# First transposes on TensorE, x alone on its DMA queue, and other steps for late weights and query units

**Profiler page.** The page is one execution under the profiler, slowest core; times in us unless marked ns, Lnnn a source line. Parts: engine busy times, 40 slices in busy tenths (PEclk is TensorE's granted clock), DMA queues, the critical chain, the costliest instruction groups (busy, mean ns, idle before and its releaser), DMA issues.

```text
span 2325.5 us, 64844 instructions; the slowest of 8 cores (2310.3 to 2325.5 us)
## 1 busy us (share of the span) xinstructions
PE 2168.3 (93%) x25336; PEld 1177.4 (51%) x25336; DVE 1079.3 (46%) x1632; ACT 1416.4 (61%) x1808; POOL 714.1 (31%) x588
## 2 busy tenths in 40 slices
PE   2899999999889999999997999999999799999998
PEld 1466665665444444444444666666555344444443
DVE  5555555654336542433433455555433653343353
ACT  4499998998744443223211999999998554332321
POOL 2555555563212211311226222222210221132122
PEclk9999999999999999999998999999999999999999
DMA  9510113336537640211285111110235673022122
GB/s 226 115 26 19 34 28 78 88 87 143 137 94 189 194 120 31 73 46 46 59 168 116 21 21 28 21 28 12 77 86 185 171 181 116 1 73 68 28 86 82
DMA packets 199143, 197.74 MB, mean 85 GB/s; under 512 B 146753, under 2 KB 156481, under 8 KB 198594
## 3 DMA queue, kind: packets, MB, share of 16 engines
q1 hardware_dynamic: 184786, 159.51, 25.4%
q0 software_dynamic: 13584, 33.57, 8.3%
q10 hardware_dynamic: 480, 0.53, 0.1%
HBM read 128.80 MB, written 50.07 MB: 77 GB/s over the span
## 4 chain that ended last, share of the span: by engine, by line
PE 81%; DVE 5%; issue 3%; DMA 3%; ACT 3%; SPq 3%; POOL 2%; ACTq 0%; DVEq 0%; POOLq 0%
PE ps L396 81%; ACT R L1029 2%; SPq L945 1%; DMA D<-D 1%; DMA R<-x 1%; POOL R L514 1%; SPq L736 1%; DVE nst_b L415 1%; DVE nst_b L416 1%; DMA vpscr<-R 0%; DVE R L1354 0%; DMA sm<-sm 0%; DVE R L1293 0%; POOL R L578 0%; ACT R L1060 0%
## 5 line engine op out<-in xcount | busy, mean ns | idle before, releaser
L396 PE MATMUL ps<-R 64*64 64x512 bf16 (+2 forms) x15456 | 1558.0, 379 | 52.9 <-ACT R L1029 9.7
L1029 ACT ACTIVATE R<-ps 128x1024 bf16<-128x1024 f32 x1024 | 1004.0, 1023 | 145.5 <-PE ps L396 128.2
L396 PEld LDWEIGHTS ps<-R 64*64 64x64 bf16 (+2 forms) x15456 | 732.5, 105 | 697.7 <-issue 213.6
L396 PE MATMUL ps<-R,WQK 64*64 64x512 bf16 (+1 forms) x4032 | 375.2, 386 | 21.9 <-DVE R L1200 12.3
L396 PE MATMUL ps<-WVO,R 64*64 64x256 bf16 (+3 forms) x4368 | 298.5, 298 | 53.2 <-DMA R<-R 46.2
L514 POOL TENSOR_TENSOR R<-R 128x512 bf16<-128x512 f32 x128 | 180.8, 1432 | 451.3 <-DVE R L1163 451.3
L427 ACT ACTIVATE nst_m<-nst_m,sm 128x1 f32<-128x1 f32 x128 | 37.3, 292 | 394.9 <-DVE nst_m L421 394.7
L396 PEld LDWEIGHTS ps<-WVO,R 64*64 64x64 bf16 (+1 forms) x4368 | 180.0, 106 | 155.7 <-issue 74.0
L396 PE MATMUL ps<-R,D 128*128 128x512 bf16 x1024 | 237.0, 385 | 23.0 <-DMA D<-D 13.7
L396 PEld LDWEIGHTS ps<-R,WQK 64*64 64x64 bf16 (+1 forms) x4032 | 162.4, 108 | 128.4 <-issue 38.1
L1215 DVE RECIPROCAL D<-D 128x512 f32<-128x512 f32 x62 | 207.7, 3350 | 5.1
(11 more groups left out here) (111 smaller groups left out, 1287.1 us busy)
## 6 DMA issues: line engine op xcount, KB each, us to landing
R<-x SPq DMA_DIRECT2D x54, 512.0 KB, 5.1
xscr<-R SPq DMA_DIRECT2D x32, 512.0 KB, 3.0
R<-xscr SPq DMA_DIRECT2D x24, 512.0 KB, 4.4
out<-R SPq DMA_DIRECT2D x24, 512.0 KB, 3.4
R<-R SPq DMA_DIRECT2D x256, 32.0 KB, 2.0
WQK<-x SPq DMA_DIRECT2D x10, 512.0 KB, 3.8
x1scr<-WQK SPq DMA_DIRECT2D x10, 512.0 KB, 4.8
R<-x1scr SPq DMA_DIRECT2D x10, 512.0 KB, 4.7
```

The lines of the kernel that those rows point to most:

```text
L396: return t.matmul(out, lhsT, rhs, start=start, stop=stop, skip_group_check=True, **kw)
L1029: sc.activation(out=P(n * 16 + kt), in_=PS[kt % 2][:, :], func=AF.Exp, scale=0.125).then_inc(ex.sem, ex.up((seq, n, kt)))
```

**Timings so far.**

- time, median of 3: 2332.6 us (2326.88 to 2572.44)
- the profiled execution: 2327.07 us, span of its slowest core 2325.5 us
- TensorE busy: 2168.3 us (93%)
- ScalarE busy: 1416.4 us (61%)
- VectorE busy: 1079.3 us (46%)
- GpSimd busy: 714.1 us (31%)
- DMA, mean: 85 GB/s
- granted TensorE clock, mean: 0.982 to 0.988 of full speed on the 8 cores

**Task.**

```python
x = x + attn_a(layernorm(x), w_q, w_k, w_v, w_o)   # 16 heads of 64, rotary q and k, softmax
x = x + ffn(layernorm(x), G1, G2)                  # complex weights, unfolded from two factors
x = x + attn_b(layernorm(x), Wqkv, Wproj)          # one head of 1024, decay mask in blocks of 128
x = x + ffn(layernorm(x), G1, G2)
# x: (16, 2048, 1024) f32
```

**Patch.** Sequence 0's x is transposed by TensorE into PSUM (banks 2 and 3) and copied by VectorE. All x loads are issued in a row. GpSimd does the first part of the angles, VectorE the rest at tiles 10 to 12, ScalarE the sines at tile 12. The scores of a group's first step wait for the key stripes one by one. In sequence 1 three query units of each group are made in steps of that same group, so that steps 24 to 26, empty before, have one each. The v weights have two buffers. Attention b's weights are loaded at other steps, its query weights once instead of twice (three tiles of them are moved within SBUF).

```diff
-        pre = [("v", 0, m) for m in range(8)] + [("k", 0, s) for s in range(4)] + [("q", 0, s) for s in range(4)]
+        pre = [("v", 0, m) for m in range(8)] + [("k", 0, s) for s in range(4)] + [("q", 0, 0)]
...
+        if seq == 0:
+            kq += [("k", g + 1, s) for s in range(4)] + [("q", g + 1, s) for s in range(4)] if g < 3 else []
+            continue
+        kq += [("q", g, s) for s in (1, 2, 3)]
+        if g < 3:
+            kq += [("k", g + 1, 0), ("k", g + 1, 1), ("k", g + 1, 2), ("q", g + 1, 0), ("k", g + 1, 3)]
...
+XT_AT = {0: (0, 1, 2, 3), 1: (4, 5), 3: (6, 7), 4: (8, 9), 6: (10, 11), 7: (12, 13), 8: (14, 15)}
+KQ_AT = [{4: ("k", 2), 9: ("q", 2), 12: ("k", 3), 17: ("q", 3)},
+         {1: ("k", 1), 3: ("q", 1), 9: ("k", 2), 11: ("q", 2), 17: ("k", 3), 19: ("q", 3)}]
+V_AT = {2: 2, 10: 3}
+BK_AT = {5: (0,), 6: (1,), 7: (2,), 8: (3,), 13: (6,), 14: (7,), 18: (4,), 19: (5,)}
+BQ_AT = {16: (0,), 20: (1,), 21: (2,), 24: (5,), 25: (6, 7)}
+BV_AT = {24: (0,), 26: (1,), 27: (2,), 28: (3,), 29: (4,), 30: (5, 6), 31: (7,)}
+WP_AT = {25: (0, 1), 26: (2, 3, 4), 27: (5, 6, 7)}
+WO_AT = [{28: (0, 1), 29: (2, 3), 30: (4, 5), 31: (6, 7)}, {24: (0, 1, 2), 25: (3, 4, 5), 26: (6, 7)}]
...
         def sp_init(sy):
-            for t in range(6):
-                sy.dma_start(out=R1f[...], in_=x_in[0, t * 128:(t + 1) * 128, :])...
+            for t in range(14):
+                sy.dma_start(out=xslot(t), in_=x_in[0, t * 128:(t + 1) * 128, :])...
+            for t in (14, 15):
+                sy.wait_ge(nap.sem, nap.at(("n1", 0, t - 10)))
+                sy.dma_start(out=xslot(t), in_=x_in[0, t * 128:(t + 1) * 128, :])...
-            for t in range(NT):
-                sy.wait_ge(nap.sem, nap.at(("n1", 0, t)))
-                sy.dma_start_transpose(out=R0[...][:, :, t * 128:(t + 1) * 128], in_=P(t))...
-                if t + 6 < NT:
-                    u = t + 6
-                    sy.dma_start(out=R1f[...], in_=x_in[0, u * 128:(u + 1) * 128, :])...
...
+        def pe_x_transpose(t, *tiles):
+            for i in tiles:
+                t.wait_ge(nap.sem, nap.at(("n1", 0, i)))
+                if i >= 2:
+                    t.wait_ge(xt_v.sem, xt_v.at(i - 2))
+                for c in range(8):
+                    r = t.transpose(tbank(i)[:, c, :], P(i)[:, c * 128:(c + 1) * 128], ident)
+                r.then_inc(xt_m.sem, xt_m.up(i))
...
         def dve_n1_first(v):
+            for t in range(NT + 2):
+                if t < NT:
+                    norm_stats(v, ("n1", 0, t), t % 8, xslot(t))
+                    dve_tables(v, t)
+                if t >= 2:
+                    v.wait_ge(xt_m.sem, xt_m.at(t - 2))
+                    v.tensor_copy(out=R0[...][:, :, (t - 2) * 128:(t - 1) * 128], in_=tbank(t))...
...
-                et = n - 24
-                g.dma_start(out=R0[:, et * 1024:(et + 1) * 1024], in_=bqT_d[et])...
-                for u in (2 * (n - 24) + 4, 2 * (n - 24) + 5):
-                    if u < 16:
-                        pool_weight_tile(g, u)
```

More of the change, by code:

```diff
@@ L66, in fill_plan @@
     for n in range(NSTEP):
[L67 to L70, removed]
+        us = [kq[n]] if n < len(kq) else []
+        if n < 24:
+            us.append(("v", n // 8 + 1, n % 8))
         elif seq == 0:
             us = [late[2 * (n - 24)], late[2 * (n - 24) + 1]]
-        elif seq == 1 and n >= 27:
+        elif n >= 27:
             us = [("o", 2 * (n - 27) + w, 0) for w in range(2)]
@@ L212, in stage, with xslot @@
             return R6b[:, o:o + 512]
+        def xslot(t):
+            if t < 4:
+                return R7[:, t * 1024:(t + 1) * 1024]
+            if t < 10 or t >= 14:
+                o = 2048 + (t - 4 if t < 10 else t - 14) * 1024
+                return R1f[:, o:o + 1024]
+            if t == 13:
+                return R2f[:, 7168:8192]
+            o = (0, 1024, 3072)[t - 10]
+            return WVOf[:, o:o + 1024]
+        ident = Db[:, 0:128]
+        identi = D[:, 512:640]
         XS = R6[:, 3072:4096]
@@ L298, in build_nc @@
         tb_v = sig("table_angle")
+        tb_p = sig("table_turns")
+        idn = sig("identity")
+        xt_v = sig("x_transposed_moved")
+        xt_m = sig("x_transposed")
         nst = sig("norm_stats")
@@ L343, in build_nc @@
         ang_in = dsig("ang_in")
-        x_ld = [dsig(f"x_ld{i}") for i in range(6)]
+        x_ld = [dsig(f"x_ld{i}") for i in range(NT)]
         tr1 = [dsig(f"tr1_{i}") for i in range(4)]
@@ L352, in build_nc @@
         wab_ld = [dsig("wab_ld0"), dsig("wab_ld1")]
-        wst_ld = [dsig(f"wst_ld{i}") for i in range(4)]
+        bv_ld = [dsig(f"bv_ld{i}") for i in range(4)]
         x1_st = [dsig(f"x1_st{i}") for i in range(2)]
@@ L357, in build_nc @@
         u_ld = dsig("u_ld")
-        wbq_ld = dsig("wbq_ld")
+        bq_ld = [dsig(f"bq_ld{i}") for i in range(8)]
+        bq_mv = dsig("bq_moved")
         bc_ld = dsig("bc_ld")
@@ L382, in build_nc @@
         plans = [fill_plan(q) for q in range(SEQ)]
[L385 to L387 removed]
+        PRE_BANKS = [[(0, 1), (0, 1), (4, 5), (0, 1), (0, 1), (6, 7), (0, 1), (0, 1), (0, 1), (4, 5), (6, 7), (0, 1),
+                      (4, 5), (6, 7), (2, 3), (4, 5)],
+                     [((0, 1), (2, 3), (4, 5))[i % 3] for i in range(13)]]
         def step_pair(n):
@@ L464, in last_pre @@
         def last_pre(seq, banks):
-            return max([k for k in range(16) if units[seq][k][3] == banks], default=None)
+            return max([k for k in range(len(plans[seq][0])) if units[seq][k][3] == banks], default=None)
         def wait_evicted(eng, seq, i):
@@ L483, in pool_init @@
             g.wait_ge(ini.sem, ini.at("const"))
+            g.dma_start(out=wvb(0), in_=wv_d[0]).then_inc(wv_ld[0].sem, wv_ld[0].up((0, 0)))
             for b in range(4):
@@ L488, in pool_init, with pool_turns, less, st @@
             g.wait_ge(ini.sem, ini.at(0))
-        def pool_loads_first(g):
-            g.dma_start(out=wvb, in_=wv_d[0]).then_inc(wv_ld.sem, wv_ld.up((0, 0)))
-            g.dma_start(out=wkb, in_=wk_d[0]).then_inc(wk_ld.sem, wk_ld.up((0, 0)))
+            g.iota(identi, [[1, 128]], base=0, channel_multiplier=-1,
+                   allow_small_or_imprecise_dtypes=True).then_inc(ini.sem, ini.up("ramp"))
+            g.wait_ge(ini.sem, ini.at("ramp"))
+            g.tensor_scalar(out=ident, in0=identi, scalar1=0.0, scalar2=None, op0=ALU.is_equal).then_inc(
+                idn.sem, idn.up(0))
+            g.dma_start(out=wkb, in_=wk_d[0]).then_inc(wk_ld.sem, wk_ld.up((0, 0)))
+        def pool_turns(g):
+            th, kk, kh, r, t6, t7 = (tabtmp[i] for i in (1, 2, 7, 3, 5, 6))
+            def less(a, b, c, key):
+                st(g.tensor_scalar(out=t7, in0=a, scalar1=-c, scalar2=None, op0=ALU.mult), (key, 0))
+                st(g.tensor_tensor(out=r, in0=t7, in1=b, op=ALU.add), (key, 1))
+            def st(ins, key):
+                ins.then_inc(tb_p.sem, tb_p.up(key))
+                g.wait_ge(tb_p.sem, tb_p.at(key))
+            g.wait_ge(ang_in.sem, ang_in.at(3))
+            st(g.tensor_scalar(out=th, in0=tabtmp[0], scalar1=angc, scalar2=None, op0=ALU.mult), "th")
+            st(g.tensor_scalar(out=kk, in0=th, scalar1=INV2PI, scalar2=MAGIC, op0=ALU.mult, op1=ALU.add), "k0")
+            st(g.tensor_scalar(out=kk, in0=kk, scalar1=MAGIC, scalar2=None, op0=ALU.subtract), "k1")
+            st(g.tensor_scalar(out=kh, in0=kk, scalar1=MAGIC_H, scalar2=None, op0=ALU.add), "kh0")
+            st(g.tensor_scalar(out=kh, in0=kh, scalar1=MAGIC_H, scalar2=None, op0=ALU.subtract), "kh1")
+            st(g.tensor_tensor(out=t6, in0=kk, in1=kh, op=ALU.subtract), "kl")
             g.dma_start(out=wqb, in_=wq_d[0]).then_inc(wq_ld.sem, wq_ld.up((0, 0)))
             g.dma_start(out=bcol[:, :], in_=bqkv_d[:, :]).then_inc(bc_ld.sem, bc_ld.up(0))
+            less(kh, th, C1, "r0")
+            less(t6, r, C1, "r1")
+            less(kh, r, C2, "r2")
+            less(t6, r, C2, "r3")
+            less(kk, r, C3, "r4")
         def pool_ones(g, seq):
@@ L521, in pool_rope, with pool_block @@
             g.wait_ge(r_add.sem, r_add.at((seq, i)))
[L523 to L533, removed]
+        def pool_block(g, seq, kind, gr):
+            if kind == "v":
+                if gr >= 2:
+                    g.wait_ge(un.sem, un.at((seq, uindex[seq][("v", gr - 2, 7)])))
+                g.dma_start(out=wvb(gr), in_=wv_d[gr]).then_inc(wv_ld[gr % 2].sem, wv_ld[gr % 2].up((seq, gr)))
+                return
+            g.wait_ge(un.sem, un.at((seq, uindex[seq][(kind, gr - 1, 3)])))
+            if kind == "k":
+                g.dma_start(out=wkb, in_=wk_d[gr]).then_inc(wk_ld.sem, wk_ld.up((seq, gr)))
+            else:
+                g.dma_start(out=wqb, in_=wq_d[gr]).then_inc(wq_ld.sem, wq_ld.up((seq, gr)))
         def pool_ffn_weight(g, ci):
@@ L561, in pool_ffn_weight, with pool_bq_tile, pool_bv_tile @@
             g.wait_ge(fw.sem, fw.at((ci, "out")))
-        def pool_weight_tile(g, u):
```

(118 more changed lines are left out.)

94 lines of the change are left out of this document (46 added, 48 removed).

**After the run.** Run time went down by 0.91%.

The changed kernel took 2309.33 us (median) against 2326.88 in the same comparison: the ratio is 0.9909, 95% interval 0.9886 to 0.9932. The medians lie 17.6 us apart, and the ratio makes it some 21 us. A second comparison on another chip gave 0.9897 (0.9877 to 0.9917). Ratios leave out runs in which one die ran at a lower clock; where such runs shift a median, only the ratio is told.

The account below looks back on a forecast made before the run. The prediction took TensorE to bound most of the kernel, but not where the change acts. It summed 9 + 12 - 1 + 13 + 3 = 36 us, from 2332.6 to 2296 us, 8 times in 10 between 2276 and 2318.

Parts of the forecast that it names:

- 9 us at the start: Ahead of sequence 0's attention: x alone on its queue brings the first rotary unit to about 61 us, gaining 9 us.
- 11 us ahead of and in sequence 1's attention: Sequence 1: three query units moved into steps save 12 us ahead of attention; steps 24 to 26 take back 1.
- 16 us in sequence 0's last steps: Sequence 0's last steps: 13 us from TensorE's wait for VectorE's copy of weight units, 3 us from shorter stalls around it.
- held by buffers whose stores are slow among bulk loads: Sequence 0's last steps: claimed cause of TensorE's 13.9 us wait for VectorE's copy; lighter, earlier loads gain 13 us.
- VectorE's work per tile should set the pace: At the start, with x early, VectorE's statistics and PSUM copy pace the tiles; first rotary unit at about 61 us.
- The term of 12: Ahead of sequence 1's attention: three of eight units paced by VectorE and GpSimd, 4.1 us each, leave the path, 12 us.
- less 1: Sequence 1's steps 24 to 26: a query unit nearly fits in each, so 1 us is taken back.
- The way to the other side: GpSimd issues first weights late, scores start later, and bulk loads in steps 5 to 21 delay rotary moves; ends at 2340 us.

**Why the time came out above the forecast, though within its range.**

The prediction put three gains into its sum: 9 us at the start, 11 us ahead of and in sequence 1's attention, 16 us in sequence 0's last steps, 36 in all. Measured were some 21 us. Two of the three gains failed, and that the time still lies within the range is in part luck: sequence 0's steps 24 to 27 gave 5.2 us that were in no term, and the third gain was right in size with another cause behind it.

**Main cause of the measured gain: the order of GpSimd's queue.** Before, loads of weight tiles that had to wait for a unit of the next step stood in it ahead of a normalisation, and that held up SyncE's stores, VectorE's copies and in the end TensorE. In the kernel before with nothing changed but the place of the weight tile loads (issued behind the normalisation of sequence 1's tile in place of ahead of it, all bytes kept) the time fell from 2330.79 to 2313.36 us, ratio 0.9913; the whole change gives 0.9909 and 0.9897 in two comparisons. By the span of the median core the order is 15.5 us of 25.8. Sequence 0's steps 30 and 31 fell from 55.6 to 40.9 us, in the whole change to 39.0, and TensorE's wait for VectorE's copy of a weight unit from 12.9 to 16.9 us on the eight cores to 1.6 to 3.0. In reverse, the changed kernel with two waits for units put back ahead of the normalisation had those steps at 50.6 us and that wait at 8.9 to 14.0.

**The last steps of sequence 0.** The prediction's 16 us were the right size (16.6 in steps 30 and 31), and it named the right wait: 13.9 us of TensorE for VectorE's copy, 1.8 after. The step that failed is the cause behind it, "held by buffers whose stores are slow among bulk loads". The stores were issued late, because SyncE's queue stood behind a tile that GpSimd could not normalise while it waited for a unit of the next step. The stores are slow: one in the chain took 10.35 us. But they stay so when the stall is gone, 8.0 us in the median against 8.9, and cost nothing while they are issued in time. With those loads only moved, the DMA share from 600 to 640 us was 0.99 and 0.62 (0.73 and 0.54 before), and TensorE still worked 19.2 of 20 us in the second of the two windows of 20 us. The gain of the lighter loads, if any, is in steps 24 to 27: 76.1 us in place of 81.3, and 81.8 with the order alone. It was seen in every kernel with the new loads and in none without, but not isolated from the others' moves.

**The start.** Forecast were 9 us, as VectorE's work per tile was to set the pace once x comes early; measured was nothing (first exp at 101.1 us, 99.3 in another execution, 100.7 before). x did come early: its last tile landed at 41.3 us in place of 67.7. The step that failed is "VectorE's work per tile should set the pace", which put the first rotary unit at 61 us; it started at 73.4, and 69.8 before (all these are medians of the cores). Two things took its place. The tables, stored and loaded after sines that now wait for tile 12, landed at 73.2 us and were the last wait, 0.1 to 0.2 us ahead of the unit on every core. Behind them stood the round itself: without any angles the unit still started only at 69.6, as statistics, normalisation, transposes and copies wait for each other, each in its engine's order with other work between: VectorE waited 18.5 us for transposes, the transposes 23.9 us for ScalarE, and 18.5 us of TensorE's own units stood ahead of transposes in the chain of waits. The first unit came out of it no earlier than with the DMA's transposes. That the later unit did not make the first exp later has a cause of its own: from the unit to the exp it took 27.8 us against 30.6, as the scores wait for one key stripe at a time. In the kernel before with that and the query units alone, the same stretch took 28.5 us. The prediction had left this stretch as it was. Another order of TensorE's units and transposes was not tried. (The exp at 101.47 us, which the prediction calls the second, is the first one of the kernel before on its slowest core; the sum does not hang on it.)

**Sequence 1's query units.** Forecast were 12 us ahead of the attention, less 1. The term of 12 was mis-sized, and the net is not to be seen in the time: the move alone gave a ratio of 1.0012 (0.9989 to 1.0035), and undoing it in the changed kernel gave 0.9891, against 0.9909 and 0.9897 with it. Ahead of the attention 6.2 us went with the move alone. Three units are 12.3 us of VectorE's and GpSimd's time, but before, the first score waited only until VectorE had read the last of eight units out of PSUM (VectorE's last product ended at 1275.49 us, the score began at 1275.62); now it needs the fifth through GpSimd and the DMA (1242.39 to 1249.05 us on the slowest core), which takes 6.5 us more. The three steps that took a query unit then cost 2.2 to 2.3 us, not 1: they were ScalarE's, busy for 45.4 of 45.7 us, and with the units it was busy for 46.2 of 48.7. With the move alone sequence 1's steps 0 to 23 took 2.8 us more as well, on every core, which leaves 1.2 us of the 6.2. In the changed kernel they did not (392.8 us against 393.0), why stays open; there the move leaves 3 to 5 us by the stretches, no more than they scatter by, and the time does not show them.

**The way to the other side**, a later start because GpSimd issues the first weights late, did not come: up to 160 us none of TensorE's waits in the changed kernel was for a weight load, and sequence 0's steps 0 to 23 took 400.7 us against 401.0 in spite of the loads moved into them.

**What to carry to other kernels.**

When an engine also issues loads, look at every load whose buffer is freed by work of a later step: whatever stands behind it in the queue is late by that wait, and so is each queue that waits for it. Read a buffer wait back to when the store was issued before blaming the store's bandwidth. And before counting a transfer's delay as gain, look for the next round of waits: x came 26 us earlier here and the first exp came no earlier.

**What the hardware showed that was not expected.**

- In the kernel with only the weight loads moved behind the normalisation, bulk loads at a DMA share of 0.99 and 245 GB/s (600 to 620 us, slowest core) left TensorE busy for 17.4 of 20 us, and at 0.62 for 19.2; on another core it was busy for 19.5 at 0.89 and 214 GB/s. So heavy traffic itself slowed these steps little; by how much was not isolated. The Trainium skill ("DMA: Bandwidth & Descriptors", section "Specifications") puts the limit of HBM for one core at about 358 GB/s. The busiest windows read here moved 246 GB/s over 20 us (40 to 60 us of the kernel before) and 310 over 10 us (1670 to 1680 us).
- From 600 to 660 us GpSimd idled 38.8 us for units when its held loads stood ahead of the normalisation, and 38.8 us for drained steps with those loads behind it. The idle time tells nothing; what it stood in front of was worth 17 us.
- TensorE was busy for 8.76 of 10 us in the empty steps, which looked like room for a unit. A query unit, a smaller filling than that of the steps before them, still made the three steps 2.3 us longer together (45.6 to 47.9).
